# Attention scores in fp32 from 32-row slices of q and k, two heads at a time

## The diff under test

Scores are taken straight from fp32 q and k: a head's 32 channels are a slice of 32 partitions, and its score is two matmuls of 32 rows. Two neighbouring heads are scored together, alternating between their slices and banks, after the head before both has been masked. The halves, the stacking DMAs and VectorE's low passes go; q, k and the scaled output row get tiles of their own (q and k double), and the order of blocks on every engine is another one.

```diff
-        hi = sb("hi", [P, CC, N], FP16)
-        lo = sb("lo", [P, CC, N], FP16)
-        qf = sb("qf", [P, 2, N])
+        y2 = sb("y2", [P, C])
+        raw_o = sb("raw_o", [P, CC, C])
...
-        kk = sb("kk", [P, 2, H, L], FP16)
-        qq = sb("qq", [P, 2, H, N], FP16)
+        kf = sb("kf", [P, 2, CC, L])
+        qf = sb("qf", [P, 2, CC, N])
...
-                        for r in part_rows:
-                            for j in range(4):
-                                sp.dma_start(stack_[32 * r:32 * r + 32, par, j:H:4, :],
-                                             part[32 * j:32 * j + 32, :, :]).then_inc(s[name + "_stacked"], 16)
...
-                        ins = act.activation(hi[:, 2 * hf + o, :], k_bank(W, hf)[:, o * L:(o + 1) * L], ACT.Identity,
+                        ins = act.activation(kf[:, par, 2 * hf + o, :], k_bank(W, hf)[:, o * L:(o + 1) * L], ACT.Identity,
...
-                        ins = act.activation(q_hi[:, 2 * hf + o, :], qf[:, o, :], ACT.Identity,
+                        ins = act.activation(qf[:, par, 2 * hf + o, :], qf[:, par, 2 * hf + o, :], ACT.Identity,
...
-                def score(slot):
+                def score_pair(slot):
...
-                    need(pe, s["masked"], n - 1)
+                    need(pe, s["masked"], n)
                     for t in range(NT):
-                        ins = pe.matmul(S_BANK[slot % 2][:, t * L:(t + 1) * L], qq[:, hb, h, t * P:(t + 1) * P], kk[:, hb, h, :],
-                                        start=(t == 0), stop=True, skip_group_check=True)
-                    ins.then_inc(s["scored"], 1)
+                        for i in range(2):
+                            c, r = (h + i) // 4, 32 * ((h + i) % 4)
+                            ins = pe.matmul(S_BANK[(slot + i) % 2][:, t * L:(t + 1) * L], qf[r:r + 32, hb, c, t * P:(t + 1) * P],
+                                            kf[r:r + 32, hb, c, :], start=(t == 0), stop=True, skip_group_check=True)
+                            if t == NT - 1:
+                                ins.then_inc(s["scored"], 1)
...
-                        ins = dve.scalar_tensor_tensor(q_lo[:, c, :], qf[:, o, :], bq_col[:, c:c + 1], q_hi[:, c, :], ALU.add,
-                                                       ALU.subtract)
...
-                        ins = dve.scalar_tensor_tensor(lo[:, c, :], k_bank(W, hf)[:, o * L:(o + 1) * L], bk_col[:, c:c + 1], hi[:, c, :],
-                                                       ALU.add, ALU.subtract)
...
+            def steady_step_order(k):
+                k.head_mask(0); k.head_mask(1); k.oqT_low(0); k.x_stats(0); k.y_scale(1); k.head_mask(2)
+                k.x_scales(2); k.x2_stats(2); k.x2_centre(3); k.head_mask(3); k.x2_max(3); k.head_mask(4)
...
```

More of the change, by code:

```diff
@@ L1 @@
+from collections import namedtuple
 from contextlib import ExitStack
@@ L56, in build @@
     JOBS = NT + NT * NCH
-    REP = 16 * 16
     assert JOBS % 2 == 0
@@ L328, in _, with blocks @@
             load_unit(3)
-            def step(b, par, A, OLD, D, W):
+            def blocks(b, par, A, OLD, D, W):
                 B2 = b - 2
@@ L405, in _, with first_step_order, second_step_order @@
-            step(0, 0, True, False, False, True)
-            step(1, 1, True, True, False, True)
+                return PoolBlocks(
+                    load, x_var, x2_add, x2_var, x_plus_bias, up_scale, gate_up, out_add, out_store)
+            def first_step_order(k):
+                k.x_var(0); k.x_plus_bias(4); k.load(4); k.load(6); k.load(8); k.load(10); k.load(12); k.load(14)
+            def second_step_order(k):
+                k.x_var(0); k.x_plus_bias(4); k.load(0); k.load(4); k.load(2); k.load(6); k.load(8)
@@ L407, in _, with ninth_step_order @@
+            def ninth_step_order(k):
+                k.x2_var(2); k.gate_up(6); k.gate_up(7); k.gate_up(8); k.gate_up(9); k.gate_up(10); k.gate_up(11)
+                k.out_store(16)
+            first_step_order(blocks(0, 0, True, False, False, True))
+            second_step_order(blocks(1, 1, True, True, False, True))
             for b in range(2, NB):
-                step(b, b % 2, True, True, True, False)
-            step(NB, 0, False, True, True, False)
-            step(NB + 1, 1, False, False, True, False)
+                steady_step_order(blocks(b, b % 2, True, True, True, False))
@@ L413, in _ @@
+            eighth_step_order(blocks(NB, 0, False, True, True, False))
+            ninth_step_order(blocks(NB + 1, 1, False, False, True, False))
         @block.scalar
@@ L471, in _, with blocks @@
             mag_unit(0)
-            def step(b, par, A, NEW, OLD, D, W):
+            def blocks(b, par, A, NEW, OLD, D, W):
                 B2 = b - 2
@@ L695, in _, with first_step_order @@
-            step(0, 0, True, True, False, False, True)
-            step(1, 1, True, True, True, False, True)
+                return ActBlocks(
+                    pro_v, pro_round_o, wo_scaled, oqT_high, k_out_1, xT_high, tT_high, up_copy, t_mag_0, t_mag_1,
+                    t_mag_2, head_exp, head_probT, group_oT, ctxT_copy, o_round, k_out_0, x_centre, x_round, x2_mag_0,
+                    x2_mag_1, q_high, gate_tanh, unit_copy, unit_mag)
+            def first_step_order(k):
+                k.pro_v(2); k.ctxT_copy(0); k.ctxT_copy(1); k.x_centre(0); k.unit_mag(2); k.x_round(2); k.k_out_0(3)
+                k.unit_copy(3); k.k_out_1(4); k.pro_round_o(3); k.wo_scaled(6); k.unit_mag(4); k.unit_copy(5)
+                k.xT_high(6); k.unit_mag(6); k.unit_copy(7); k.unit_mag(8); k.unit_copy(9); k.q_high(7); k.q_high(8)
+                k.unit_mag(10); k.head_exp(12); k.head_exp(13); k.unit_copy(11); k.head_probT(13); k.unit_mag(12)
+                k.head_probT(14); k.head_exp(14); k.head_exp(15); k.unit_copy(13); k.unit_mag(14); k.head_probT(15)
+                k.unit_copy(15)
@@ new lines, in second_step_order @@
+            def second_step_order(k):
+                k.head_probT(0); k.ctxT_copy(0); k.unit_mag(0); k.group_oT(1); k.head_exp(0); k.unit_copy(1)
+                k.head_exp(1); k.ctxT_copy(1); k.head_probT(1); k.head_exp(2); k.x_centre(0); k.unit_mag(2)
+                k.head_probT(3); k.head_probT(2); k.x_round(2); k.k_out_0(3); k.head_exp(3); k.unit_copy(3)
+                k.head_probT(4); k.k_out_1(4); k.head_exp(4); k.head_exp(5); k.unit_mag(4); k.group_oT(5)
+                k.xT_high(6); k.head_probT(5); k.head_exp(6); k.head_exp(7); k.head_probT(6); k.unit_copy(5)
+                k.unit_mag(6); k.head_probT(8); k.head_probT(7); k.unit_copy(7); k.q_high(7); k.head_exp(8)
+                k.head_exp(9); k.unit_mag(8); k.q_high(8); k.unit_copy(9); k.group_oT(9); k.head_probT(9)
+                k.unit_mag(10); k.head_exp(10); k.head_exp(11); k.head_probT(10); k.unit_copy(11); k.head_probT(11)
+                k.head_exp(12); k.head_probT(12); k.head_exp(13); k.unit_mag(12); k.unit_copy(13); k.group_oT(13)
+                k.head_probT(13); k.head_exp(14); k.head_probT(14); k.head_exp(15); k.unit_copy(15); k.o_round(15)
+                k.head_probT(15)
@@ new lines, in steady_step_order @@
+            def steady_step_order(k):
+                k.head_exp(0); k.head_probT(0); k.oqT_high(0); k.ctxT_copy(0); k.head_exp(1); k.x_centre(0)
+                k.ctxT_copy(1); k.head_probT(1); k.head_probT(2); k.head_exp(2); k.k_out_0(3); k.group_oT(1)
+                k.head_exp(3); k.x_round(2); k.head_probT(3); k.head_probT(4); k.x2_mag_0(3); k.x2_mag_1(3)
+                k.head_exp(4); k.head_exp(5); k.group_oT(5); k.head_probT(5); k.k_out_1(4); k.head_probT(6)
+                k.up_copy(6); k.xT_high(6); k.head_exp(6); k.up_copy(7); k.head_exp(7); k.gate_tanh(6); k.gate_tanh(7)
+                k.up_copy(8); k.head_exp(8); k.head_probT(8); k.gate_tanh(8); k.head_probT(7); k.up_copy(9)
+                k.head_exp(9); k.q_high(7); k.gate_tanh(9); k.up_copy(10); k.t_mag_0(10); k.q_high(8); k.gate_tanh(10)
+                k.group_oT(9); k.t_mag_1(10); k.t_mag_2(11); k.head_exp(10); k.up_copy(11); k.head_probT(9)
+                k.head_exp(11); k.gate_tanh(11); k.head_probT(10); k.tT_high(12); k.t_mag_0(12); k.t_mag_1(12)
+                k.head_probT(12); k.t_mag_2(13); k.head_probT(11); k.head_exp(12); k.head_exp(13); k.group_oT(13)
+                k.tT_high(14); k.head_probT(13); k.head_exp(14); k.head_probT(14); k.head_exp(15); k.head_probT(15)
+                k.o_round(15)
@@ new lines, in eighth_step_order @@
+            def eighth_step_order(k):
+                k.oqT_high(0); k.head_probT(0); k.head_exp(0); k.head_exp(1); k.head_exp(2); k.head_exp(3)
+                k.group_oT(1); k.head_probT(1); k.head_probT(2); k.head_probT(3); k.head_probT(4); k.x2_mag_0(3)
+                k.x2_mag_1(3); k.head_exp(4); k.head_exp(5); k.group_oT(5); k.head_probT(5); k.head_probT(6)
+                k.up_copy(6); k.up_copy(7); k.gate_tanh(6); k.head_exp(6); k.head_exp(7); k.up_copy(8)
```

(128 more changed lines are left out.)

261 lines of the change are left out of this document (68 added, 193 removed).

## What the kernel has to compute

```python
q = _w8a8_linear(x, wq, bq).reshape(B, N, H, D).transpose(0, 2, 1, 3)
k = (cond @ wk.T + bk).reshape(B, L, H, D).transpose(0, 2, 1, 3)
v = (cond @ wv.T + bv).reshape(B, L, H, D).transpose(0, 2, 1, 3)
scores = jnp.einsum('bhnd,bhld->bhnl', q, k) * inv_sqrt_d + mask[:, None]
attn = jax.nn.softmax(scores, axis=-1)
o = jnp.einsum('bhnl,bhld->bhnd', attn, v)
...
x = x + jnp.tanh(g_xattn[0]) * _L0_xattn_ref(_layernorm(x, axis=-1), ctx_2048, ...)
x = x + jnp.tanh(g_ffn[0]) * _L0_ffn_ref(_layernorm(x, axis=-1), w_gate, w_up, w_down, ...)
```

## The kernel as it stood

| | before |
|---|---|
| time, median of 3 (us) | 636.78 (636.06 to 639.3) |
| profiled execution, time (us) | 635.0 |
| profiled execution, span (us) | 633.2 |
| granted TensorE clock, mean | 0.936 |
| VectorE busy (us, share) | 544.7, 86% |
| TensorE busy | 486.6, 77% |
| ScalarE busy | 476.3, 75% |
| GpSimd busy | 226.3, 36% |
| chain that ended last | DVE 36%, PE 28%, issue 12%, ACT 10% |

### Its profile

The page is one execution under the profiler, slowest core; times in us unless marked ns, Lnnn a source line. Parts: engine busy times, 40 slices in busy tenths (PEclk is TensorE's granted clock), DMA queues, the critical chain, the costliest instruction groups (busy, mean ns, idle before and its releaser), DMA issues.

```text
span 633.2 us, 10703 instructions
## 1 busy us (share of the span) xinstructions
PE 486.6 (77%) x3200; PEld 309.3 (49%) x3200; DVE 544.7 (86%) x1354; ACT 476.3 (75%) x1160; POOL 226.3 (36%) x210
## 2 busy tenths in 40 slices
PE   1558487758998899899979988999899877582733
PEld 1546366436744665475446545754575453241311
DVE  2799898879899999999999899989999986876683
ACT  0697699989987799689878887988799876742150
POOL 1402422102362447154524452454337232702310
PEclk9889679989999999999999999999999996967768
DMA  8814543540133013202410250034004100000000
GB/s 284 267 40 126 159 122 95 136 125 14 27 90 104 33 41 97 83 34 61 119 39 35 67 149 34 4 80 137 35 5 97 34 35 1 1 1 34 0 1 33
DMA packets 52106, 45.54 MB, mean 72 GB/s; under 512 B 7889, under 2 KB 42705, under 8 KB 52049
## 3 DMA queue, kind: packets, MB, share of 16 engines
q1 hardware_dynamic: 45504, 31.48, 17.8%
q0 software_dynamic: 3488, 12.85, 6.4%
q10 hardware_dynamic: 3056, 0.54, 0.5%
HBM read 23.87 MB, written 4.19 MB: 44 GB/s over the span
## 4 chain that ended last, share of the span: by engine, by line
DVE 36%; PE 28%; issue 12%; ACT 10%; SPq 1%; DMA 1%; POOL 1%; DVEq 0%; ACTq 0%
DVE prob L1233 6%; DVE ts L1427 4%; PE bank_u L775 3%; DVE q L1134 3%; DVE gate L1293 3%; PE bank_t L819 3%; PE bank_g L775 3%; PE bank_s L756 2%; DVE t_sb L1181 2%; PE bank_a L762 2%; PE bank_o L859 2%; ACT prob L571 2%; PE bank_g L989 2%; DVE t_sb L1129 2%; PE bank_g L995 2%
## 5 line engine op out<-in xcount | busy, mean ns | idle before, releaser
L571 ACT ACTIVATE prob<-prob,neg_max 128x256 f32<-128x256 f32 x256 | 127.2, 502 | 4.3 <-DVE neg_max L1233 4.3
L1233 DVE CUSTOM_DVE_ANT_0 prob<-bank_s,mask_sb 128x256 f32<-128x256 f32 x256 | 97.0, 418 | 12.6 <-PE bank_t L819 6.8
L819 PE MATMUL bank_t<-ident,prob 128*128 128x128 f32 x512 | 79.9, 281 | 26.8 <-ACT prob L571 19.8
L368 POOL TENSOR_TENSOR up<-up,wgu_scale 128x512 f32<-128x512 f32 (+1 forms) x42 | 56.6, 1347 | 89.0 <-ACT up L551 89.0
L582 ACT ACTIVATE probT<-bank_t 128x512 f32<-128x512 f32 x128 | 74.5, 589 | 18.5 <-PE bank_t L819 18.0
L819 PEld LDWEIGHTS bank_t<-ident,prob 128*128 128x128 f32 x512 | 60.6, 143 | 48.9 <-ACT prob L571 33.5
L378 POOL TENSOR_TENSOR up<-gate,up 128x512 f32<-128x512 f32 (+1 forms) x48 | 64.4, 1341 | 23.2 <-DVE up L1297 17.5
L756 PE MATMUL bank_s<-kk,qq 128*128 128x256 f16 x256 | 48.1, 283 | 23.9 <-DVE neg_max L1233 12.6
L383 POOL TENSOR_TENSOR x<-x,qf 128x512 f32<-128x512 f32 x14 | 19.3, 1380 | 106.1 <-DVE qf L1441 106.1
L775 PE MATMUL bank_g<-wguT,x2T 128*128 128x512 bf16 (+1 forms) x192 | 47.8, 373 | 4.1 <-DVE gate L1293 3.3
L571 ACT ACTIVATION_READ_ACCUMULATOR prob<-prob,neg_max 128x1 f32 x256 | 49.8, 195 | 0.0
(11 more groups left out here) (204 smaller groups left out, 1202.0 us busy)
## 6 DMA issues: line engine op xcount, KB each, us to landing
qq<-rows SPq DMA_DIRECT2D x128, 64.0 KB, 2.0
x_in<-in_x_dram SPq DMA_DIRECT2D x8, 512.0 KB, 3.6
c_in<-in_ctx_dram SPq DMA_DIRECT2D x8, 512.0 KB, 3.6
kk<-hi SPq DMA_DIRECT2D x64, 64.0 KB
kk<-lo SPq DMA_DIRECT2D x64, 64.0 KB
out_dram<-x POOLq DMA_DIRECT2D x8, 512.0 KB, 3.2
t_sb<-in_L_ffn_w_down_dram POOLq DMA_DIRECT2D x4, 704.0 KB, 6.8
mask_sb<-in_mask_BxSxS_ff_dram SPq DMA_DIRECT2D x8, 256.0 KB, 3.8
```

Source lines behind the costliest of these rows:

```text
L368: pool.tensor_tensor(up[:, c % 2, 0:w], up[:, c % 2, 0:w], wu_scale[:, off:off + w], ALU.mult).then_inc(s["u_scaled"], 1)
L571: ins = act.activation(prob[:, head_par, t, :], prob[:, head_par, t, :], ACT.Exp, bias=neg_max[:, head_par, t:t + 1], scale=-1.0, accum_ou ...
L819: ins = pe.transpose(T_BANK[1 - hp][:, lc * N + t * P:lc * N + (t + 1) * P], prob[:, 1 - hp, t, lc * P:(lc + 1) * P], ident[:, :])
L1233: ins = dve.tensor_tensor_reduce(prob[:, hp, t, :], S_BANK[hp][:, t * L:(t + 1) * L], mask_sb[:, hb, t, :], -1.0, 3.4e38, ALU.add, ALU.min ...
```

## Expected

The prediction took VectorE to set the pace of the six steady steps. From 636.8 us it subtracted 19 us for these steps and 7 us for the first step, giving about 611 us, range 596 to 631 us.

## Timing with the edit

Faster: a run takes 1.3% less time than it did.

| | before | after |
|---|---|---|
| time, median (us) | 636.78 (636.06 to 641.62, 7 runs) | 628.88 (627.65 to 633.41, 7 runs) |
| ratio to before | | 0.9874, 95% interval 0.9838 to 0.9910 |
| span of the profiled execution (us) | 633.2 | 628.6 |
| mean of five steady steps (us) | 60.58 | 61.42 |

What follows compares the result with a forecast made beforehand.

Steps and rivals of the forecast that it cites:

- I had counted 7 us for this: First step: TensorE's 9.1 us wait for the stacked copies goes, ScalarE's weight work fills some of the gap; 7 us gained.
- The 19 us from the six steady steps: Six steady steps, each 3.2 us shorter: 3.8 us of VectorE low passes gone, 0.6 us charged for pairs.
- A step takes what VectorE needs plus some 3 us of waits.: Steady steps: VectorE, busy 56.78 of 60 us, sets the pace, so removing 3.8 us of its work shortens the step.
- TensorE's time hardly moves.: Scores in steady steps: fp32 matmul of 256 columns at 0.22 us, two heads of a pair side by side in row slices.
- The charge of 0.6 us a step for scoring in pairs: Steady steps: pairs take away the lead of one bank over the other, costing 0.6 us a step.
- The path to the other side: Steady steps: row slices do not overlap, TensorE gets 3.5 us more, step 61.5 us, total near 640 us; chance of slower 0.08.

## Afterwards

### Why the prediction was wrong

The time went the way forecast and lay within the range, but the gain was 7.9 us where 26 us were forecast. The main cause of the measured gain is the first step: the first score no longer waits for the DMAs that stacked q, starts at 61.13 us instead of 72.51 us, and the first output of step 2 comes 9.1 us earlier. With 16 copies of q put back in the first step, which nothing reads but the first score waits for, the kernel took 643.7 us instead of 628.9 us. I had counted 7 us for this; the mechanism was right and the size a little low.

The 19 us from the six steady steps did not come; they got longer, from 60.58 to 61.42 us. Two steps of the argument failed.

- "A step takes what VectorE needs plus some 3 us of waits." This is the step that cost the prediction. VectorE was busy 56.8 of 60 us, and I read a busy share of 95% as a bound. The chain that ended last, which passed through VectorE for only 36% of the span before and through TensorE for 28%, spoke against it. With only VectorE's low passes left out of the old kernel, and fp16 scores kept, the step went from 60.58 to 61.60 us and the time to 647.9 us. Part of the removed passes had filled time in which the next operation would have waited anyway: where two low passes (0.88 us) went, a wait of 0.97 us for TensorE came. Another part came back as passes that GpSimd slowed (1.80 instead of 0.69 us in one place), so that VectorE's busy time fell by only 1.3 us a step. In the changed kernel with its scores in fp16 it did fall, to 53.5 us, and the step still took 60.4 us.
- "TensorE's time hardly moves." The slices do run side by side, as forecast: the two heads of a pair are done 0.04 us apart. But I took one record of the trace for one matmul. The sixteen records of 3.46 us from which I had the price, those of the k projection, were eight fp32 matmuls, 0.43 us each and not 0.22 us. Two heads went from 0.46 to 1.06 us, and a step's TensorE work from 54.4 to 58.9 us of 61.4 us. The Trainium skill, "FP8 and Floating Point Precision", section "TensorE Precision Notes", counts four passes for true fp32. The traces come close to it: 0.43 us for 256 columns of an fp32 matmul is 3.7 times the 0.23/2 = 0.115 us of one of the two fp16 score matmuls of a head.

How much each failure cost: with the same slices in fp16 TensorE was busy 4.8 us less per step, yet the step at nearly the full clock was 60.4 us, only 1.0 us shorter, and the whole kernel, at 633.2 us, not faster: its other four steps took 62.1 to 63.3 us, with the granted clock down to 0.94 in one stretch. With GpSimd's scaling left out as well (7.8 us per step), fp32 scores gave 61.6 us and fp16 scores 60.0 us a step. So the dearer scores cost 1.0 to 1.6 us a step, which covers the step's growth of 0.8 us. Of the 4.0 us between the forecast step (3.2 us shorter) and the measured one (0.8 us longer) the other 2.4 to 3.0 us are the first failure, with whatever the pairs and the new orders cost, which no run separates. VectorE was relieved of 3.8 us of passes a step, TensorE of 4.8 us, GpSimd of 7.8 us, and none of this, nor all three together, brought the step clearly below 60 us. With all three, TensorE was busy 53.8 us of a step of 59.99 us, VectorE 53.7, ScalarE 50.7 and GpSimd 17.9: the load of no single engine fills it. Followed through that step, the chain that ended last spends some 24 us on VectorE, 14 on ScalarE, 11 on TensorE and 9 in issue (time in which an engine waited for nothing that the profile shows). It goes from engine to engine. That the order in which they hand work to one another holds the step is what remains, but it is argued and not shown; which hand-off closes such a loop was not isolated and stays open.

The charge of 0.6 us a step for scoring in pairs was not seen where I had looked for it: VectorE waited 4.1 us for scores in the whole run, against 5.1 us before. The path to the other side was slices that do not overlap, with a step of 61.5 us. The step came out at 61.4 us, but the slices do overlap: the number was met by another cause, the doubled price.

### What to carry to other kernels

In a pipeline with a fixed order on each engine, a busy share of 95% does not by itself make an engine the bound; look at what its next operation waits for once the work is gone, before pricing the work at its full duration. Count records against the matmuls in the code before taking a price from them. Look for serial waits in the first step, before any pipelining: here a first score 11.4 us earlier was worth 9.1 us at step 2, and it was all of the gain.

### What the runs showed of the hardware that was not expected

- Two matmuls on separate 32-row slices overlap even when all of one head's matmuls are issued ahead of the other's: a pair took 1.13 us alternating and 1.14 us head after head, and the two heads were done 0.04 and 0.06 us apart.
- VectorE and GpSimd stretch each other: a VectorE pass over two SBUF operands took 1.80 us instead of 0.69 us when a GpSimd product had started 0.02 us earlier, and the GpSimd product 1.66 us instead of 1.27 us when VectorE had started first. The Trainium skill, "SBUF — State Buffer", section "Who interferes with whom", describes a port pair that the two engines share and that one of them holds for a whole instruction. The trace agrees in the main: the VectorE pass ended 0.55 us after the GpSimd product had ended at 377.85 us, a little less than the 0.69 us that it takes alone.
- Cheaper scores came with a lower clock: with fp16 slices the granted clock from 180 to 240 was 0.94, part of the stretch at 1.2 GHz (TensorE busy 53.6 of 60 us), with fp32 slices 1.00 (57.4 us). The kernel before had 1.00 in the same stretch, at 53.5 us, and fp16 slices with GpSimd's scaling left out had 0.98 to 1.00 in all five steps. Why the clock fell in the one and not in the others is open.
- One queue's issuing can be the wait: in the kernel before, SyncE's stacking DMAs were issued one after another at some 0.60 us each from 60.67 to 70.32 us, while the last landing took 2.02 us.
